# Self-loop dot products of a graph layer: one row for each unit in place of columns, with the row passed through memory

## The diff under test

The dot becomes one matmul for each unit: We2 is the weights (one column), and the 512 rectified columns are streamed, so the result is one row of 512 on one partition. ScalarE copies that row from PSUM to `dot_row`, at the head of each of its passes, and SyncE stores it to a table in memory, `dot_rows`. The bank holds one unit, so each dot waits for the copy of the one before. VectorE's copy of four units' columns goes. Attend loads the table as 128 x 784, applies the sigmoid and stores it as it lies; the seven transposes and seven copies that turned the columns go.

```diff
-def embed(nc, k, x, outT, x1, h, h_turnedT, units):
+def embed(nc, k, x, outT, x1, h, h_turnedT, dot_rows, units):
...
+        dot_row = m.sb("dot_row", [1, BATCH, UNIT])
+        DOTS = dot_rows.rearrange("u (a s) -> u a s", a=1)
...
-                over_units(sp, units, [(0, load), (10, store_x1), (19, store_h)], RING)
-                for q in x1_stored + h_stored + hT_stored:
+                def store_dot(s):
+                    sp.wait_ge(dot_kept, s.u + 1)
+                    sp.dma_start(DOTS[s.u], dot_row[:, s.slot % BATCH]).then_inc(dot_stored[s.slot % BATCH], 16)
+
+                over_units(sp, units, [(0, load), (10, store_x1), (19, store_h), (21, store_dot)], RING)
+                for q in x1_stored + h_stored + hT_stored + dot_stored:
...
-                over_units(act, units, [(4, ends_batch(root), NEXT), (0, normalise), (18, copy_h), (18, pair), (17, affine),
+                def keep_dot(s):
+                    act.wait_ge(dot_product, s.u + 1)
+                    if late(s, BATCH):
+                        act.wait_ge(dot_stored[s.slot % BATCH], batch(s) * 16)
+                    act.activation(dot_row[:, s.slot % BATCH], dots[0:1], ACT.Copy).then_inc(dot_kept, 1)
+
+                over_units(act, units, [(4, ends_batch(root), NEXT), (20, keep_dot), (0, normalise), (18, copy_h), (18, pair), (17, affine),
...
             def _(dve):
-                def keep_dot(s):
-                    dve.wait_ge(dot_product, s.u + 1)
-                    dve.tensor_copy(k["loop_dot"][:, bass.ds(s.u * TILES - (BATCH - 1) * TILES, COLS)],
-                                    dots[:, 0:COLS]).then_inc(dot_kept, 1)
-
                 def activate(s):
...
-                over_units(dve, units, [(20, ends_batch(keep_dot)), (4, ends_batch(invert), NEXT), (11, measure2), (3, ends_batch(total), NEXT),
+                over_units(dve, units, [(4, ends_batch(invert), NEXT), (11, measure2), (3, ends_batch(total), NEXT),
...
                 def dot(s):
...
-                    if s.slot % BATCH == 0 and late(s, BATCH):
-                        pe.wait_ge(dot_kept, batch(s))
-                    for t in range(TILES):
-                        at = column(s, t)
-                        last = pe.matmul(dots[:, at:at + 1], pair_hidden[:, s.slot % 2, t * P:(t + 1) * P], k["We2"][:], start=True, stop=True)
-                    last.then_inc(dot_product, 1)
+                    if late(s, 1):
+                        pe.wait_ge(dot_kept, s.u)
+                    pe.matmul(dots[0:1], k["We2"][:], pair_hidden[:, s.slot % 2], start=True, stop=True).then_inc(dot_product, 1)
...
-def attend(nc, k, x1, h, hT, rel_rows, keep_rows, out, units):
+def attend(nc, k, x1, h, hT, rel_rows, dot_rows, keep_rows, out, units):
...
-    per = next(q for q in range(P, 0, -TILES) if units * TILES % q == 0)
-    pieces = units * TILES // per
...
-        rest_rows = m.sb("rest_rows", [per, pieces, P])
+        loop_dot = m.sb("loop_dot", [P, units * TILES])
...
-                    pe.wait_ge(loops_ready, 1)
-                    for i in range(pieces):
-                        last = pe.transpose(edge_ps[0:per, i // 4, i % 4 * P:(i % 4 + 1) * P], loop_rest[:, i * per:(i + 1) * per], k["ident"][:])
-                    last.then_inc(loops_turned, 1)
-                    pe.wait_ge(rest_ready, 1)
                     over_units(pe, units, delayed(AHEAD, [
...
-                    act.activation(loop_rest[:], k["loop_dot"][:], ACT.Sigmoid, bias=be2_less[:], scale=-1.0).then_inc(loops_ready, 1)
-                    act.wait_ge(loops_turned, 1)
-                    for i in range(pieces):
-                        last = act.activation(rest_rows[:, i, :], edge_ps[0:per, i // 4, i % 4 * P:(i % 4 + 1) * P], ACT.Copy)
-                    last.then_inc(rest_ready, 1)
-                    act.wait_ge(rest_ready, 1)
-                    act.dma_start(keep_rows.rearrange("(b q) s -> q b s", q=per), rest_rows[:]).then_inc(keep_stored, 16)
+                    flat = lambda table: table.rearrange("a b -> (a b)").rearrange("(p n) -> p n", p=P)
+                    act.dma_start(loop_dot[:], flat(dot_rows)).then_inc(loops_loaded, 16)
+                    act.wait_ge(loops_loaded, 16)
+                    act.activation(loop_rest[:], loop_dot[:], ACT.Sigmoid, bias=be2_less[:], scale=-1.0).then_inc(loops_ready, 1)
+                    act.wait_ge(loops_ready, 1)
+                    act.dma_start(flat(keep_rows), loop_rest[:]).then_inc(keep_stored, 16)
                     over_units(act, units, delayed(AHEAD, [
...
-    for name in ("edges", "loop_dot", "dinv"):
+    for name in ("edges", "dinv"):
...
-        embed(nc, k, x, outT, x1, h, hT, units)
-        attend(nc, k, x1, h, hT, rel_rows, keep_rows, out, units)
+        dot_rows = table("dot_rows", [units, UNIT])
+        embed(nc, k, x, outT, x1, h, hT, dot_rows, units)
+        attend(nc, k, x1, h, hT, rel_rows, dot_rows, keep_rows, out, units)
...
```

More of the change, by code:

```diff
@@ L1245, in embed @@
             m.ps(n, [P, UNIT]) for n in ("x1_turned", "w1_ps", "h_turned", "h_back", "pair_ps", "dots"))
-        x_loaded, o_loaded, x1_stored, h_stored, hT_stored = (m.sems(n, BATCH) for n in ("x_loaded", "o_loaded", "x1_stored", "h_stored", "hT_stored"))
+        x_loaded, o_loaded, x1_stored, h_stored, hT_stored, dot_stored = (
+            m.sems(n, BATCH) for n in ("x_loaded", "o_loaded", "x1_stored", "h_stored", "hT_stored", "dot_stored"))
         (cleared, summed, centre_ready, part_product, part_ready, fold_product, folded,
@@ L1790, in attend @@
             m.sems(n, BATCH) for n in ("h_loaded", "keep_loaded", "rel_loaded", "x1_loaded", "stored"))
-        (rows_clear, cleared, folded, loops_ready, loops_turned, rest_ready, keep_stored, slots_ready, passed, pick_ready,
+        (rows_clear, cleared, folded, loops_loaded, loops_ready, keep_stored, slots_ready, passed, pick_ready,
          edges_turned, edges_ready, pre_product, hidden_ready, dot_product, weight_ready, weighted_ready, sum_product, kept_ready,
@@ L1794, in attend @@
          squared, scaled_v, widened, rooted, inverted, shifted, n1_ready, scaled_ready, n2_ready, out_ready) = (
-            m.sem(n) for n in ("rows_clear", "cleared", "folded", "loops_ready", "loops_turned", "rest_ready", "keep_stored",
+            m.sem(n) for n in ("rows_clear", "cleared", "folded", "loops_loaded", "loops_ready", "keep_stored",
                                "slots_ready", "passed", "pick_ready", "edges_turned", "edges_ready", "pre_product",
```

## What the kernel has to compute

```python
# x: 100000 x 128, float32; 50000 edges plus one self-loop for each node
x = layernorm(x + gcn(x, src, dst, ...))          # layer 0
# layer 1
h = relu(ln(x @ W1 + b1, g1, bt1))
h_src = h[row]
ef = concatenate([h_src, h[col]], axis=1)
edge_weights = sigmoid(relu(ef @ We1 + be1) @ We2 + be2)[:, 0]   # We2: 128 x 1
aggr = segment_sum(edge_weights[:, None] * h_src, col, n)
gate = sigmoid(concatenate([h, aggr], -1) @ Wg + bg)
h_new = gate * aggr + (1 - gate) * h
x = layernorm(x + ln(h_new, g2, bt2))
```

## Where the time went without the edit

| | before |
|---|---|
| time, median of 3 runs | 3746.26 us |
| time of the profiled execution | 3743.65 us |
| its span | 3741.9 us |
| TensorE busy over the span | 3127.2 us (84%) |
| VectorE busy | 3171.7 us (85%) |
| ScalarE busy | 2686.3 us (72%) |
| mean granted TensorE clock | 0.982 |
| first and last dot matmul of embed | 1438.8 and 2276.7 us |
| landing of a 256 KB load in embed (emb_o_in, median) | 2.9 us |

### Its profile

How to read it: one execution, slowest core, us unless ns; L and a number is a source line. 1 busy time by engine, 2 the same in 40 slices (tenths; PEclk the granted TensorE clock), 3 DMA queues, 4 the chain that set the end, 5 groups by cost and what they waited for, 6 DMA issues and landing times. The chain is left out here.

```text
span 3741.9 us, 87826 instructions
## 1 busy us (share of the span) xinstructions
PE 3127.2 (84%) x19833; PEld 2373.6 (63%) x19833; DVE 3171.7 (85%) x9657; ACT 2686.3 (72%) x5751; POOL 2117.6 (57%) x2203
## 2 busy tenths in 40 slices
PE   0012229999999968999999998999999999999993
PEld 0002216666666647888888886777777777777772
DVE  3879976777777778888888873799999999999997
ACT  0018875666666637888888884588898898898898
POOL 2015547777777737877877874444444444444430
PEclk9999999999999979999999998999999999999996
DMA  2039976787787757888888876577777777777773
GB/s 59 6 127 353 354 276 202 232 231 233 234 231 231 233 179 262 301 297 296 300 298 295 301 259 200 173 226 234 232 232 235 234 230 234 234 231 235 231 219 122
DMA packets 492584, 869.42 MB, mean 232 GB/s; under 512 B 71082, under 2 KB 99256, under 8 KB 492364
## 3 DMA queue, kind: packets, MB, share of 16 engines
q1 hardware_dynamic: 452124, 813.78, 66.5%
q0 software_dynamic: 38752, 53.67, 6.2%
q10 hardware_dynamic: 1600, 0.80, 0.1%
HBM read 584.09 MB, written 309.39 MB: 239 GB/s over the span
## 5 line engine op out<-in xcount | busy, mean ns | idle before, releaser
L1864 POOL DMA_INDIRECT att_rows<-h,att_slot_src x588 | 639.1, 1087 | 721.4 <-DVE att_slot_src L2032 313.5
L1105 POOL DMA_INDIRECT conv_rows<-messages,conv_slot_src x588 | 597.8, 1017 | 201.2 <-issue 177.0
L1192 ACT ACTIVATE conv_own_x<-conv_y_in,k_roots 128x128 f32<-128x128 f32 x784 | 250.4, 390 | 211.0 <-DMA conv_y_in<-messages 210.4
L1991 ACT ACTIVATE att_n1n<-att_n,att_small,att_guess 128x128 f32<-128x128 f32 x784 | 340.6, 487 | 1.1 <-DVE att_scaled L2096 1.0
L2004 ACT ACTIVATE att_out_sb<-att_n,att_small,att_guess 128x128 f32<-128x128 f32 x784 | 339.3, 488 | 0.0
L790 POOL TENSOR_SCALAR msg_rows<-msg_rows,msg_inverse,msg_offset 128x128 f32<-128x128 f32 x196 | 163.9, 848 | 276.1 <-DVE msg_offset L756 276.1
L1468 POOL TENSOR_SCALAR emb_x_out<-emb_mixed,emb_small 128x128 f32<-128x128 f32 x392 | 221.5, 573 | 136.6 <-DVE emb_small L1432 136.6
L1477 POOL TENSOR_TENSOR emb_x_biased<-emb_x_out,k_bt_row 128x512 f32<-128x512 f32 x196 | 248.9, 1270 | 72.5 <-DVE emb_x_out L1441 71.0
L1027 DVE TENSOR_TENSOR conv_hot<-c_lane,k_slot_rel 128x384 f32<-128x384 f32 x196 | 109.4, 558 | 188.5 <-PE conv_sum_ps L212 188.5
L806 PE MATMUL msg_edges<-msg_ones,msg_hot 96*128 96x1 bf16 x588 | 46.9, 172 | 228.4 <-DVE msg_hot L737 228.4
L1383 DVE BATCH_NORM_STATS2 emb_stats<-emb_hidden 128x6 f32<-128x128 f32 x784 | 167.8, 277 | 80.8 <-ACT emb_hidden L1321 80.8
(11 more groups left out here) (217 smaller groups left out, 9696.7 us busy)
## 6 DMA issues: line engine op xcount, KB each, us to landing
msg_rows<-in_x SPq DMA_DIRECT2D x49, 1024.0 KB, 7.5
messages<-msg_rows SPq DMA_DIRECT2D x49, 1024.0 KB
conv_y_in<-messages SPq DMA_DIRECT2D x196, 256.0 KB
conv_scale_in<-scale_rows SPq DMA_DIRECT2D x196, 256.0 KB, 3.6
outT<-conv_o_out SPq DMA_DIRECT2D x196, 256.0 KB
emb_x_in<-in_x SPq DMA_DIRECT2D x196, 256.0 KB
emb_o_in<-outT SPq DMA_DIRECT2D x196, 256.0 KB, 2.9
x<-emb_x_biased SPq DMA_DIRECT2D x196, 256.0 KB
```

Source lines behind the costliest of these rows:

```text
L1105: pool.indirect_dma_start(out=rows[:, s.slot, t, :], out_offset=None, in_=y, in_offset=bass.IndirectOffsetOnAxis(ap=slot_src[:, s.slot, t: ...
L1192: last = act.activation(own_x[:, b, t, :], y_in[:, s.slot, t, :], ACT.Copy, scale=k["roots"][:, 1, bass.ds(s.u * TILES + t, 1)])
L1864: pool.indirect_dma_start(out=rows[:, s.slot, c, :], out_offset=None, in_=h, in_offset=bass.IndirectOffsetOnAxis(ap=slot_src[:, at:at + 1] ...
L1991: last = act.activation(n1n[:, b, t, :], n1[:, s.slot, t, :], ACT.Identity, bias=small[:, c, 4, at:at + 1], scale=guess[:, c, 1, at:at + 1])
```

## Expected

The prediction took TensorE to set the pace of the embed loop, busy for all 200.00 us of the stretch. Its terms, +8 +2 +3, were summed to about +12 us, giving 3758 us, range 3744 to 3783.

## Measured

Change in run time: +4.2%.

The changed kernel takes 3902.14 us (median of 4 runs, 3895.84 to 3907.99) against 3747.52 us (4 runs, 3742.07 to 3749.8): ratio 1.0415, 95% interval 1.0401 to 1.0429, some 155 us slower. Its profiled execution spans 3906.2 us.

A forecast was written before the change was run, and what follows sets the result against it.

The forecast's parts named there:

- +8: Embed, TensorE: the dot's slot grows from 0.82 to 0.86 us, about +0.04 us a unit over 196 units, +8 us.
- +2: Embed, ScalarE: its row copy fits, but waiting for the dot makes hidden, measure2 and leaky later; 0 to +4 us.
- +3: End of embed: last two dots alternate on one bank with a ScalarE copy, last row must land in memory; +3 us.
- The slow side it feared: Embed: ScalarE has no slack left and sets the pace, kernel up to 3785 us; no separate chance given.
- The faster side: Embed: VectorE without its copy gives leaky earlier, TensorE's small waits vanish, dot's slot no longer; about 3738 us; faster 0.11.
- Nothing back from the seven transposes and copies that the attention lost: Attention's start: seven transposes and copies go, but its first product waits for gathered rows, so no time is gained.

## Review

### Why the prediction was wrong

The forecast was 3758 us with a slowdown as the likeliest case; the time was 3902 us. The direction was right, the size was not: a kernel some 155 us slower and not 12. The forecast's terms, +8, +2 and +3, add up to 13 and not 12, which changes nothing. About 113 us of the loss are in the attention and 43 in embed, and neither has the cause that the forecast gave, so that the direction was right is in part luck.

**The main cause was not in the forecast at all: VectorE's instructions for the attention loop were loaded anew in every lap, because the change had moved them.** The forecast looked at the attention only for what its first product waits for, and put the rest of the stage at nothing: it took its loop as untouched. The loop's instructions are the same 312, but with the copies of the dots gone from VectorE's embed code, and its unrolled head 8 units shorter for it, they stand 173 places earlier. In the changed kernel VectorE stops twice a lap with nothing to wait for, 80.5 us in 15 laps, while the DMA queue for instructions moves 0.61 MB in 900 us, where in the kernel before it moves nothing; laps take 62.24 us against 56.28, 113 us over 19 laps. With 173 never executed instructions ahead of that code, and nothing else changed, the laps were 56.28 us again and the kernel fell from 1.0415 to 1.0113 times the kernel before, 113 us. The kernel before, with 81 such instructions and nothing else changed, showed the stops and went to 1.0241 times its time, with laps of 61.11 us. The two places with stops are 173 + 83 = 256 places apart, the branch counted; the two without are 2 apart.

The Trainium skill, page Runtime: NRT & Kernel Launch, section Instruction fetch mechanics, tells why a place can matter: most engines hold two blocks of 256 instructions, and a taken branch to a block not held waits for a fetch. From that, 312 instructions lie in two blocks or in three, by where they begin, and with three the turn of the loop should find its first block gone. The traces agree with it: one stop stands at the turn and one some 26 instructions behind it (30 in the kernel before with moved code), and both come and go with the place alone. As an estimate from the Trainium skill's 256 instructions a block, a boundary there has the next one at about 282, still inside the 312; 173 places further on, where there are no stops, the loop has a boundary at about 109 and the next only at 365, behind its end. No run here shows the blocks themselves.

**The dot's slot on TensorE.** The forecast set 0.82 us today against 0.86 for a stream of 512 columns, +8 us over 196 units. The 0.86 was right for the stream: with the weights padded to 128 columns the dot took 0.86 us. (Even so the +8 us did not come: embed with padded weights took 836.6 us from first to last dot against 837.9 before the change. The product behind the dot lost 0.03 us of its slot, 0.44 against 0.47, which the forecast did not look at.) What failed is the step that gave the new dot the slot of the pair product, the neighbouring product that also streams 512 columns: the shapes differ in the weights, 128 columns against one (and so in the result, 128 partitions against one, which no run tells apart). With one column no weights are loaded ahead at either edge of the dot: the slot of the product ahead grew from 0.89 to 0.98 us and the dot's own is 0.95. So the term is (0.98 + 0.95) - (0.89 + 0.82) = 0.22 us a unit, 43 us, and embed took 42.9 longer. With padded weights, and VectorE's attention code put back in its place, embed came back to those 836.6 us and the kernel to 0.9998 times the kernel before.

The Trainium skill, page TensorEngine Tiling (Array Packing), section Key Properties, states that a change of the tiling mode drains TensorE. If a one-column load stands in another mode than a full one, that is the gap at both edges; the traces show the missing overlap and its 0.09 us at each, and not the mode: no run here shows which mode either load stands in.

**ScalarE.** The forecast said that its copy of each row would fit and cost 0 to 4 us through later hidden rows. That step held: with the copy cut from 0.587 to 0.173 us, embed was 4.3 us shorter and the kernel's time the same within its interval. The slow side it feared, ScalarE as the pace, did not come: ScalarE still had 22 us in 200 to spare.

**The faster side.** The forecast's case for a faster kernel rested on TensorE's small waits for the rows named leaky, which VectorE makes. Between 1600 and 2200 us the weight loads waited for them for 3.4 us before and 3.1 after: there was next to nothing to win, and it was not won.

**The stage's end.** The forecast said +3 us for the last copy and store. From the last dot to the attention's first copy of slots it was 7.8 us against 6.7. The step held, with a smaller size.

**Nothing back from the seven transposes and copies that the attention lost.** Right: its first transposes of gathered rows started 9.0 us after its first copy of slots (2341.02 against 2332.03), and before the change 8.2 us (2291.59 against 2283.42).

What stays open: why the kernel before with moved code loses 4.8 us a lap and the changed kernel 6.0. The stops themselves are alike, 74.9 / 15 = 5.0 and 80.5 / 15 = 5.4 us a lap. TensorE's mean granted clock in the loop was 0.96 and 0.95 in these two, with 13 to 14 us in 300 idle, against 1.00 without the stops; how much of the loss is that lower clock was not tested. Open too are the 4.6 us by which the changed kernel's profiled execution reached the first dot later, ahead of all that the change edits.

### What to carry to other kernels

Where a long loop of an engine slows down in a stage that a change did not touch, look for stops whose releaser is "issue" at the loop's turn, and for an instruction queue that moves data while the loop runs; then move that code with never executed instructions ahead of it before blaming data or layout. The Trainium skill, page Runtime: NRT & Kernel Launch, section Instruction fetch mechanics, gives the size of a block as 256 instructions; as an estimate from that, a loop that is longer is the one to watch after any edit ahead of it on the same engine. Only one of 312 was measured here. So time an edit with that loop's place held fixed, or the verdict is on the place.

A matmul with one weight column between matmuls with 128 was not cheap at its edges: before holding a vector as weights, compare with the same vector padded to 128 columns, which here gave 0.2 us a unit back.

### What the runs showed of the hardware

- A loop of 312 VectorE instructions ran at 56.28 us a lap in one place and at 62.24 or 61.11 in another, with the same operations; the stops were up to 3.4 us each, and the instruction queue moved 0.61 or 0.60 MB in 900 us.
- In those slower laps TensorE was idle for 13 to 14 us in 300, and its mean granted clock was 0.95 or 0.96 where it had been 1.00.
- Loading one column of weights is short (80 ns against 192 for 128), yet it costs about 0.09 us at the edge before it and 0.09 at the edge behind it (slots of 0.98 and 0.95 us against 0.89 and 0.86), and no load ran ahead there; with 128 columns, mostly zeros, both were gone.
- A copy of 512 numbers on a single partition took ScalarE 587 ns, as long as one of 128 x 512 (588 ns before the change).
